# Attention and feed-forward layer on 8 cores: weight loads behind x, queries ahead of keys, first feed-forward blocks inside the last attention slots, softmax scaling by eight narrow products

### What is the reference?

```python
def attn(x, Wq, bq, Wdown, bdown, Wup, bup, Wout, bout):   # 16 heads of 64
    q = x @ Wq + bq
    kv = (x @ Wdown + bdown) @ Wup + bup                   # latent of 256
    q = q.reshape(B, T, H, Dh); k, v = jnp.split(kv.reshape(B, T, H, 2 * Dh), 2, axis=-1)
    q = apply_rope(q); k = apply_rope(k)                   # same angle for all heads of a token
    att = jnp.einsum('bthd,btgd->bthg', q, k) / sqrt(Dh)   # heads against heads, per token
    out = jnp.einsum('bthg,btgd->bthd', softmax(att), v)
    return out.reshape(B, T, D) @ Wout + bout

def ffn(x, w_gate, w_up, w_down):                          # int weights / 127, hidden 3072
    return (silu(x @ wg.T) * (x @ wu.T)) @ wd.T

x = x + layernorm(attn(layernorm(x), ...))
x = x + layernorm(ffn(layernorm(x), ...))
```

### Which lines change?

- The loads of w_v, w_k and w_q come behind the four x blocks of tile 0, w_q in two halves; w_o comes in four quarters at slots -2 to 4; constants are split and come later. The 48 weight preparation blocks start at slot -2 instead of -14, one every 2.6 slots instead of 2.8.
- For tiles 1 to 7 the query projections come earlier (slots 1 to 9) and most key projections last (slots 7 to 12); the moves and the masks of queries are issued at slots 10 and 11, those of keys at 11, 13 and 14. Tile 0 has its own order (keys first).
- qab and kab are split into one buffer for each parity, and the SBUF layout is arranged so that the first buffers of the feed-forward stage lie over attention buffers that are free in tile 7. From slot 112, the first of tile 7, the eight first feed-forward blocks are loaded, normalised, transposed as jobs F and summed, one every two slots, and the first five weight pieces are loaded.
- The softmax rows are scaled by eight VectorE products of 128x64 with a scalar per partition, in place of one product of 128x512 with a broadcast operand.
- The normalisation, the residual sum and the store of an attention block come one slot later.

```diff
-LN1_STAT = {0: 1, 1: 10, 2: 12, 3: 13}
-LN1_LOAD_AT = {0: -2, 1: 0, 2: 7, 3: 11}
-PROJ = {0: ["L0"], 1: ["L1", "Q0"], 2: ["V0", "V1", "Q1"], 3: ["K0", "K1"],
-        4: ["K2", "K3"], 5: ["V2", "V3", "Q2"], 6: ["V4", "V5", "Q3"],
-        7: ["K4", "K5"], 8: ["K6", "K7"], 9: ["V6", "V7", "Q4"], 10: ["Q5"],
-        11: ["Q6"], 12: ["Q7"]}
+LN1_STAT = {0: 0, 1: 8, 2: 10, 3: 12}
+LN1_LOAD_AT = {0: -3, 1: 3, 2: 5, 3: 7}
+PROJ = {0: ["L0"], 1: ["L1", "Q0"], 2: ["V0", "V1", "Q1"], 3: ["Q2"], 4: ["Q3"],
+        5: ["V2", "V3", "Q4"], 6: ["V4", "V5", "Q5"], 7: ["K0", "K1"], 8: ["Q6"],
+        9: ["V6", "V7", "Q7"], 10: ["K2", "K3", "K4", "K5"], 11: ["K6"], 12: ["K7"]}
+
+PROJ0 = {0: ["L0"], 1: ["L1"], 2: ["V0", "V1", "K0"], 3: ["K1", "K2"],
+         4: ["V2", "V3", "K3"], 5: ["K4", "K5"], 6: ["V4", "V5"], 7: ["K6", "K7"],
+         8: ["V6", "V7"], 9: ["Q0", "Q1"], 10: ["Q2", "Q3"], 11: ["Q4", "Q5"],
+         12: ["Q6", "Q7"]}
+
+MOVE = {"K0": (5, 11), "K1": (8, 13), "mK": (9, 14), "Q": (13, 10), "mQ": (14, 11)}
...
         out += [("X", t + 2, b) for b in range(4) if XT_SLOT[b] == s]
+    if n >= F_AT + 4 and (n - F_AT) % 2 == 0 and (n - F_AT - 4) // 2 < 8:
+        out.append(("F", 0, (n - F_AT - 4) // 2))
...
-            at = -14 + (i * 28) // 10
+            at = -2 + (i * 26) // 10
...
-                    if s == 5:
+                    if s == MOVE["K0"][T > 0]:
                         sp.wait_ge(S["a_job"], A_COUNT[JOB_AT[("K", T, 3)]])
-                        sp.dma_start(kab[0:64, par, 8:12, :], kab[64:128, par, 0:4, :]
+                        sp.dma_start(kab[par][0:64, 8:12, :], kab[par][64:128, 0:4, :]
                                      ).then_inc(S["shK0"], 16)
-                    if s == 9:
+                    if s == MOVE["K1"][T > 0]:
                         sp.wait_ge(S["a_job"], A_COUNT[JOB_AT[("K", T, 7)]])
-                        sp.dma_start(kab[0:64, par, 12:16, :], kab[64:128, par, 4:8, :]
+                        sp.dma_start(kab[par][0:64, 12:16, :], kab[par][64:128, 4:8, :]
                                      ).then_inc(S["shK1"], 16)
-                    if s == 10:
+                    if s == MOVE["mK"][T > 0]:
                         sp.wait_ge(S["shK0"], 16 * (T + 1))
                         sp.wait_ge(S["shK1"], 16 * (T + 1))
-                        sp.dma_start(kab[64:68, par, 0:8, :],
+                        sp.dma_start(kab[par][64:68, 0:8, :],
                                      cb_mask[1].rearrange("p g c t -> p (g c t)").rearrange(
                                          "p (c x) -> p c x", c=8)).then_inc(S["mkK"], 16)
-                    if s == 13:
+                    if s == MOVE["Q"][T > 0]:
                         sp.wait_ge(S["a_job"], A_COUNT[JOB_AT[("Q", T, 7)]])
                         for w in range(4):
                             gs = slice(16 * w, 16 * w + 16)
                             sp.dma_start(
-                                qab[0:64, par, gs, 8:16, :].rearrange("p g c t -> p g (c t)"),
-                                qab[64:128, par, gs, 0:8, :].rearrange("p g c t -> p g (c t)")
+                                qab[par][0:64, gs, 8:16, :].rearrange("p g c t -> p g (c t)"),
+                                qab[par][64:128, gs, 0:8, :].rearrange("p g c t -> p g (c t)")
                                 ).then_inc(S["shQ%d" % w], 16)
-                    if s == 14:
+                    if s == MOVE["mQ"][T > 0]:
+                        if T > 0:
+                            sp.wait_ge(S["p_s"], 8 * (T - 1) + 3)
                         for w in range(4):
                             gs = slice(16 * w, 16 * w + 16)
                             sp.wait_ge(S["shQ%d" % w], 16 * (T + 1))
                             sp.dma_start(
-                                qab[64:68, par, gs, 0:8, :].rearrange("p g c t -> p g (c t)"),
+                                qab[par][64:68, gs, 0:8, :].rearrange("p g c t -> p g (c t)"),
                                 cb_mask[0, :, gs, :, :].rearrange("p g c t -> p g (c t)")
                                 ).then_inc(S["mkQ%d" % w], 16)
                 if (n - 9) % 4 == 0 and 0 <= (n - 9) // 4 < NBLK:
                         sp.dma_start(xres[64 * a:64 * a + 64, B % 2, :],
...
+                if n == F_AT:
+                    sp.wait_ge(S["p_job"], FREE_JOBS)
+                    sp.wait_ge(S["p_s"], F_AT // 2)
+                if n >= F_AT and (n - F_AT) % 2 == 0 and (n - F_AT) // 2 < 8:
+                    f_load((n - F_AT) // 2)
+                if n >= F_AT + 3 and (n - F_AT - 3) % 2 == 0 and (n - F_AT - 3) // 2 < NRING:
+                    g = (n - F_AT - 3) // 2
+                    sp.wait_ge(S["pout0"], prep_stored(2 * g))
+                    sp.wait_ge(S["pout1"], prep_stored(2 * g + 1))
+                    piece(g)
...
-                    if i == 1:
+                    root(mv1[:, i % 4, :], EPS).then_inc(S["g_rs1"], 1)
+                    if i == 3:
                         gp.dma_start(w_v, wuv_r).then_inc(S["wl_v"], 16)
-                        gp.dma_start(w_q, wq_r).then_inc(S["wl_q"], 16)
                         gp.dma_start(w_k, wuk_r).then_inc(S["wl_k"], 16)
-                    if i == 3:
-                        gp.wait_ge(S["cst"], 16 * 9)
+                        for h in range(2):
+                            gp.dma_start(w_q[:, :, h * 512:(h + 1) * 512],
+                                         wq_r[:, :, h * 512:(h + 1) * 512]
+                                         ).then_inc(S["wl_q%d" % h], 16)
+                        gp.wait_ge(S["cst"], 16 * 7)
                         gp.tensor_scalar(bq8, bqr, 0.125, None, ALU.mult
                                          ).then_inc(S["g_bq8"], 1)
-                        for k in range(3):
-                            gp.dma_start(pin[:, k, :, :], ffw_r[k]).then_inc(S["pin%d" % k], 16)
-                if n == -8:
-                    gp.dma_start(w_o, wo_r).then_inc(S["wl_o"], 16)
+                if n == -4:
+                    for k in range(3):
+                        gp.dma_start(pin[:, k, :, :], ffw_r[k]).then_inc(S["pin%d" % k], 16)
+                if n in (-2, 0, 2, 4):
+                    c = n + 2
+                    gp.dma_start(w_o[:, c:c + 2, :], wo_r[:, c:c + 2, :]
+                                 ).then_inc(S["wl_o"], 16)
+                if n >= F_AT + 2 and (n - F_AT) % 2 == 0 and (n - F_AT - 2) // 2 < 8:
+                    f_root((n - F_AT - 2) // 2)
                 if (n - 13) % 4 == 0 and 0 <= (n - 13) // 4 < NBLK:
                     B = (n - 13) // 4
                     gp.wait_ge(S["v_aga"], B + 1)
...
+                elif kind == "F":
+                    pe.wait_ge(S["f_ln"], b + 1)
+                    for c in range(8):
+                        mm = pe.transpose(psbf[:, bank, c * 128:(c + 1) * 128],
+                                          xl2[:, b % 2, c * 128:(c + 1) * 128], ident)
...
-                    if q % 2 == 0:
-                        pe.wait_ge(S["mkQ%d" % (q // 2)], 16 * (T + 1))
+                    if q in (0, 2):
+                        pe.wait_ge(S["mkQ%d" % q], 16 * (T + 1))
+                        pe.wait_ge(S["mkQ%d" % (q + 1)], 16 * (T + 1))
...
+            def f_apply(F):
+                act.wait_ge(S["f_rs"], F + 1)
+                act.wait_ge(S["yl%d" % (F % 2)], 16 * (F // 2 + 1))
+                if 2 <= F < 10:
+                    act.wait_ge(S["p_job"], JOB_AT[("F", 0, F - 2)] + 1)
+                elif F >= 10:
+                    act.wait_ge(S["f_x"], F - 9)
+                act.activation(xl2[:, F % 2, :], yld[:, F % 2, :], AF.Identity,
+                               bias=mvF[:, F % 8, 3:4], scale=mvF[:, F % 8, 2:3]
+                               ).then_inc(S["f_ln"], 1)
+
...
+                if n >= F_AT + 3 and (n - F_AT - 3) % 2 == 0 and (n - F_AT - 3) // 2 < 8:
+                    f_apply((n - F_AT - 3) // 2)
...
+                elif kind == "F":
+                    l, q = divmod(FBLOCK[b], 4)
+                    ev = dve.tensor_copy(xB[:, :, :, l, q * 128:(q + 1) * 128],
+                                         psbf[:, bank, :].rearrange(
+                                             "p (j k q) -> p j k q", j=2, k=4))
...
+            def f_stats(F):
+                dve.wait_ge(S["yl%d" % (F % 2)], 16 * (F // 2 + 1))
+                stats(F, stF[:, F % 8, :], mvF[:, F % 8, :], yld[:, F % 2, :], "f_st", "f_ag")
+
+            def f_sums(P):
+                if P < 4:
+                    dve.wait_ge(S["v_job"], V_COUNT[JOB_AT[("F", 0, 2 * P + 1)]])
+                else:
+                    dve.wait_ge(S["f_xe"], 2 * P - 6)
+                q = P % 4
+                r = slice(q * 128, (q + 1) * 128)
+                B11, B12 = xB[:, 0, :, 0, r], xB[:, 0, :, 1, r]
+                B21, B22 = xB[:, 1, :, 0, r], xB[:, 1, :, 1, r]
+                dve.tensor_tensor(xS[:, 0, :, r], B21, B11, ALU.subtract)
```

(179 more changed lines are left out.)

182 lines of the change are left out of this document (36 added, 146 removed).

### Where does the old version spend its time?

How to read it: one execution, slowest core, us unless ns; L and a number is a source line. 1 busy time by engine, 2 the same in 40 slices (tenths; PEclk the granted TensorE clock), 3 DMA queues, 4 the chain that set the end, 5 groups by cost and what they waited for, 6 DMA issues and landing times.

```text
span 1734.4 us, 29572 instructions; the slowest of 8 cores (1722.0 to 1734.4 us)
## 1 busy us (share of the span) xinstructions
PE 1379.1 (80%) x9280; PEld 620.1 (36%) x9280; DVE 1148.4 (66%) x1728; ACT 669.0 (39%) x1234; POOL 576.3 (33%) x746
## 2 busy tenths in 40 slices
PE   0646968668787662299888899989899989899993
PEld 0223433333343231144333344434344434344441
DVE  1236757577666662579676777876787777788743
ACT  1334645445565441244331254432344422444312
POOL 2344546464565542357601420002500013400006
PEclk9968989888898886599999999999999999999996
DMA  9888779796697735389964774445754535854445
GB/s 172 163 177 206 163 176 212 176 230 157 170 212 170 182 120 158 118 233 237 240 224 156 245 246 149 149 134 211 250 207 149 175 136 195 260 196 152 135 152 170
DMA packets 213297, 319.33 MB, mean 184 GB/s; under 512 B 114928, under 2 KB 148720, under 8 KB 212848
## 3 DMA queue, kind: packets, MB, share of 16 engines
q1 hardware_dynamic: 202056, 292.78, 55.8%
q0 software_dynamic: 11088, 24.65, 9.5%
HBM read 258.65 MB, written 74.97 MB: 192 GB/s over the span
## 4 chain that ended last, share of the span: by engine, by line
PE 53%; DMA 14%; SPq 12%; DVE 9%; issue 5%; POOL 4%; ACT 2%; DVEq 0%; POOLq 0%; ACTq 0%
PE ps L701 27%; PE ps L761 12%; PE ps L591 5%; DMA dn_s<-poutb 4%; PE ps L584 3%; DMA qab<-cb_mask 3%; SPq L307 2%; DMA yld<-y_s 2%; SPq L264 2%; SPq L286 2%; PE ps L561 2%; DMA kab<-kab 1%; DVE hs L1052 1%; SPq L324 1%; DMA xin<-x 1%
## 5 line engine op out<-in xcount | busy, mean ns | idle before, releaser
L701 PE MATMUL ps<-xS,ring 128*128 128x512 bf16 x1920 | 462.7, 382 | 38.4 <-DVE cd L1174 18.4
L701 PEld LDWEIGHTS ps<-xS,ring 128*128 128x128 bf16 x1920 | 174.7, 98 | 295.6 <-issue 119.0
L761 PE MATMUL ps<-ring,hs 128*128 128x512 bf16 x960 | 220.3, 389 | 7.8 <-DVE hs L1052 7.8
L701 PE MATMUL ps<-xB,ring 128*128 128x512 bf16 x768 | 201.7, 386 | 0.0
L435 POOL TENSOR_SCALAR mvF<-mvF 128x1 f32<-128x1 f32 x32 | 24.6, 767 | 453.2 <-DVE mvF L943 451.8
L591 PE MATMUL ps<-w_o,aoT 128*128 128x512 bf16 x512 | 150.7, 448 | 9.1 <-ACT aoT L792 9.1
L882 ACT COPY gpost<-ps 128x512 f32<-128x512 f32 x96 | 56.2, 586 | 242.2 <-PE ps L701 240.1
L761 PEld LDWEIGHTS ps<-ring,hs 128*128 128x128 bf16 x960 | 95.2, 100 | 123.8 <-issue 20.4
L804 ACT ACTIVATE pex<-ps,nmx 128x64 bf16<-128x64 f32 x512 | 118.8, 335 | 21.4 <-DVE nmx L983 21.4
L584 PE MATMUL ps<-xlnT,w_q 128*128 128x512 bf16 x512 | 122.1, 382 | 1.4 <-DVE ob L963 1.0
L1091 DVE TENSOR_TENSOR hb<-gpost,sg 128x2048 bf16<-128x2048 f32 x44 | 111.0, 2523 | 0.0
(11 more groups left out here) (95 smaller groups left out, 2155.0 us busy)
## 6 DMA issues: line engine op xcount, KB each, us to landing
ring<-gu_s SPq DMA_DIRECT2D x96, 896.0 KB, 6.2
ring<-dn_s SPq DMA_DIRECT2D x48, 896.0 KB, 4.7
xin<-x SPq DMA_DIRECT2D x64, 256.0 KB, 6.4
xres<-x SPq DMA_DIRECT2D x64, 256.0 KB, 6.4
y_s<-ob SPq DMA_DIRECT2D x32, 512.0 KB, 5.2
yld<-y_s SPq DMA_DIRECT2D x32, 512.0 KB, 5.6
yres<-y_s SPq DMA_DIRECT2D x32, 512.0 KB, 6.2
y<-cd SPq DMA_DIRECT2D x64, 256.0 KB, 4.4
```

The source lines that it names most:

```text
L701: mm = pe.matmul(psap[:, bank, :], ring[:, g % NRING, w0:w0 + 128], rhs, start=(k == 0 and M not in ("M7", "M6")), stop=(k == 3), skip_gro ...
L761: mm = pe.matmul(psap[:, bank, :], lhsT, ring[:, g % NRING, r * 512:(r + 1) * 512], start=(c == 0 and M not in ("M7", "M6")), stop=(c == 1 ...
```

### What were the times without the change?

| quantity | value |
|---|---|
| time, median of 3 runs | 1742.79 us (1741.73 to 1751.89) |
| the profiled execution: time, span | 1735.97 us, 1734.4 us |
| spans of the 8 cores | 1722.0 to 1734.4 us |
| busy share: TensorE, VectorE, ScalarE, GpSimd | 80%, 66%, 39%, 33% |
| DMA volume, mean rate | 319.33 MB, 184 GB/s |
| TensorE's waits for the query mask (first 720 us) | 70.6 us in 8 waits, longest 10.9 |
| TensorE's waits for the transposed copies of softmax rows | 31.8 us in 27 waits |
| one feed-forward block on VectorE: statistics, copy | 2 x 682 ns + 209 ns, 675 ns |
| one sum of 128x512 into xS on VectorE | 0.41 to 1.37 us, five for each pair of blocks |

### What was predicted before the run?

TensorE was taken to bound the unchanged feed-forward stage of 1,004 us. Prologue, w_o in tile 0, tiles, seam and softmax scaling summed as 1742.8 - 22 + 4 - 46 - 50 + 4 = about 1633 us, range 1600 to 1680.

### What happened to the run time?

New time over old: 1.0116, so slower.

| | before | after |
|---|---|---|
| median time | 1744.8 us | 1766.26 us (1759.18 to 1768.59) |
| ratio | | 1.0116, 95% interval 1.0087 to 1.0146 |
| span of the profiled core | 1734.4 us (core 5) | 1757.6 us (core 1) |
| VectorE busy | 66% | 70% |
| first gate product of the feed-forward stage, mean of 8 cores | 722 us | 730 us |

The change made the kernel 1.2% slower, where 6.3% faster was forecast. The times and ratios of the experiments are those of the faster of two states of the chip, since in some executions of any of these kernels the cores of a die run some per cent longer at a lower clock.

The account below looks back on a forecast made before the run.

Parts of the forecast that it names:

- the 46 us to be won in the tiles: Tiles 1 to 7: queries ahead of keys, 64 us instead of 72 over five tiles, 6 less on tile 6: 46 less.
- its 4 us for the narrow products: Softmax scaling in the attention tiles: eight narrow products for one wide, priced at plus 4 us given VectorE's idle time.
- Prologue: Before tile 0: weights behind x, w_o and first preparation blocks later, start near 88 us instead of 110.3, 22 less.
- 4 were allowed for the weights in it: Tile 0: it then carries the load of w_o, 4 us more.
- 7 MB of weights in the queues: Before tile 0: the fourth x block lands only at 37.8 us, with 7 MB of weights in the queues.
- called the key mask small: Starts of tiles 1 to 7: with queries ahead of keys, only the small key mask is last; half a stall allowed for.
- Seam: Last output projection (665 us) to first gate product (730): eight blocks' work moved into the last tile, net 50 us less.
- the feed-forward stage, which I called untouched: Stage after attention, 1,004 us: TensorE is the bound and the change leaves it alone.
- The forecast's 0.8 to 1.6 us for a group of eight: Softmax scaling: eight narrow products may take 0.8 to 1.6 us, against 1.19 us for one 512 wide.
- The way to the other side that was named: Attention pairs: narrow products 0.4 us each beside GpSimd, 128 us on VectorE's way, ending near 1760 us; slower: 0.03.

### Why was the prediction wrong?

The forecast was 1633 us, range 1600 to 1680. Measured were 1766.26 us against 1744.8 before, 133 us above the forecast. Two steps failed above all: a slot's delay that the sum left out decided the sign, and the 46 us to be won in the tiles weren't there.

**Main cause of the slowdown: a part of the change that the sum left out.** The normalisation, the residual sum and the store of each attention block come one slot later. With these three steps put back one slot, and nothing else, the changed kernel takes 1738.3 us, a ratio of 0.9928 (0.9902 to 0.9954) to before in place of 1.0116 (1.0087 to 1.0146): the late slot alone turned a small gain into a loss, and cost about 33 us. Two things hang on it. The output buffer ob has two halves, so the projection of block B can be read into it only when the store of block B-2 has landed; that reading comes three slots behind the store's issue before, and two after. And SyncE, which issues all transfers in order, waits for the residual sum of block B-2 ahead of the load of the residual x of block B. In the tiles of the changed kernel VectorE stood 56 us for the store, 9 us before, and not at all with the three steps put back. SyncE's queue stood 121 us for that sum, 20.5 us before and 39 with the steps put back; but its waits of all kinds from 163 to 630 us add up to 185 us in the changed kernel and 191 with the steps put back. So VectorE's wait for the store is the likelier path of the two. No run held one without the other, nor moved one of the three steps alone. I had read the step in the diff and named no price for it, though in the trace of before VectorE already waits for this store three times, and one slot is 4.5 us of a tile of 72.

**The rest of the miss, by stretches.** With those three steps and the wide product both put back the kernel took 1718.51 us, a ratio of 0.9821 (0.9793 to 0.9849), and the forecast without its 4 us for the narrow products would be 1629. So about 90 us of the miss lie elsewhere. These are the profiled cores, in us, with that form as "both back"; tile 1 starts with the first product behind its masks:

| stretch | before | changed | both back | forecast of the difference |
|---|---|---|---|---|
| to the start of tile 1 | 171.2 | 163.8 | 165.8 | -22 + 4 |
| tiles 1 to 6 | 425.8 | 472.2 | 429.3 | -46 |
| last tile, to the first gate product | 133.4 | 97.5 | 93.6 | -50 |
| feed-forward stage | 1004.0 | 1024.2 | 1027.4 | 0 |

**Prologue: right in direction, 14 us instead of 22.** With the weights behind x, the last x block of tile 0 landed at 23.2 us instead of 37.8, and tile 0 started at 96.7 us instead of 110.5. TensorE then stood 17.8 us for the query masks of tile 0, which its new order puts last, against 6.2 before. Tile 0 itself took 6 us longer, where 4 were allowed for the weights in it. The forecast spoke of 7 MB of weights in the queues ahead of the fourth x block; the issues of the first 45 us carry about 5 MB of weights and constants.

**Tiles: the step that missed by most, apart from the late slot as well.** I took TensorE's waits for query masks as time that moving the queries forward would mostly free, and called the key mask small. But the key mask waits for the moves of the keys, and TensorE now waits for it about as long (us in total, times, longest). First before, with 6.2 us at tile 0 in it, then for tiles 1 to 7 with both put back:

```profile
PE ps L620 <- DMA qab<-cb_mask: 70.6, 8, 10.9
```

```profile
PE ps L658 <- DMA kab<-cb_mask: 62.4, 7, 11.2
```

That is 64.4 us in seven waits before and 62.4 in seven now. A wait that ends last at the tile's start was exchanged for another, and tiles 1 to 6 took 429.3 us against 425.8 before. A run of that form with the old order of jobs and moves measured 0.978 (0.9736 to 0.9823) against 0.9821 (0.9793 to 0.9849): the new order brought nothing, and more likely cost a few us. Whether the transfers' total (DMA share 0.85 with both put back, from 96 to 640 us) or the key chain by itself sets the floor was not tried.

**Seam: the gap went, two costs were underestimated.** The gap from the end of the last projection, 665 us, to the first gate product, 730, is gone. The last tile took 97.5 us from its masks to the first gate product (635.9 to 733.4), against 133.4 before (597.0 to 730.4): 36 us less instead of 50. And the feed-forward stage, which I called untouched, became longer, 1018 us instead of 1005 as a mean of the cores, and 1024 instead of 1004 on the profiled ones. Of these 20 us, 14 were lost in the first 24 gate and up units: 733.4 to 914.1 us, against 730.4 to 896.9. Before, GpSimd's preparation of the down weights had begun 15 us ahead of the first gate product, at 715.4; after the change it begins 18 us behind it, at 751.1, so all of it falls beside these units. TensorE's waits there for weight pieces rose by 6 us, first before, then after:

```profile
PE ps L701 <- DMA ring<-gu_s: 7.4, 4, 3.0
```

```profile
PE ps L740 <- DMA ring<-gu_s: 13.8, 7, 4.2
```

That this overlap is the cause of the longer stage is argued, not tried.

**Narrow products: I allowed 4 us and they cost 14 to 19.** With the wide product put back alone the ratio was 1.0035 (1.0009 to 1.0061) instead of 1.0116; with the early finish in both, 0.9821 instead of 0.9928. The forecast's 0.8 to 1.6 us for a group of eight is right for an undisturbed one: 1.25 us. But the mean in the changed kernel was 166.7 us / 64 = 2.6 us, since a narrow product is held up while GpSimd works. A group beside one residual sum of 2.35 us took 3.4 us, and one beside four GpSimd operations took 5.75. The Trainium skill says of this, in "SBUF — State Buffer", section "SBUF: two separate sides", that VectorE and GpSimd share a pair of ports, that a GpSimd operation or a VectorE operation in a two-port mode, whichever starts first, has it for the whole instruction, and that the other blocks fully; the traces agree, with 1.25 us alone and 1.25 + 2.35 = 3.6 against 3.4 measured beside a sum. The wide product is also held up (its mean was 1.19 us in the tiles of before, its shortest 0.67), but it enters once, whereas each of eight short instructions can meet the next GpSimd operation: in the group that took 5.75 us, four products in a row took 2.34, 1.20, 1.19 and 0.71 us, each about as long as the GpSimd operation beside it (2.37, 1.14, 1.14, 0.66). With GpSimd's preparation sums cut to 8 of 256 columns the mean of a group fell from 2.6 to 127.1 us / 64 = 2.0 us.

**The way to the other side that was named was the wrong one.** It had the narrow products cost 128 us and end at 1760. The time came out close to that by luck, in another way: those products cost 14 us in the changed kernel, 19 in the form with the early finish, and about 35 when put alone into the kernel before (1784.4 us, ratio 1.0199). With the wide product back in the changed kernel, VectorE's wait for the store rose from 56 to 106 us and the time fell only 0.8%.

With both losses taken out, the rest of the change is worth 1.8%, where 6.5% was forecast for it.

### What carries over to other kernels?

Put a price on every line of a diff that shifts a step by a slot: list what waits for it, in which buffer's turn and on which in-order queue, and compare the slack left with the slot's length. When a wait at a stage's start is to be removed, work out which transfer lands last afterwards; the gain is only the difference between the two. And a wait that shrinks is no proof that it set the time: SyncE's wait for the sum fell by 80 us here while its waits together stayed the same. One part undone that moves the time little shows little of the others: here the wide product gave 14 us back while the wait for the store doubled, so suspects need to be undone together and apart.

### What did the runs show of the hardware?

Eight VectorE products of 128x64 in bf16 take 1.25 us alone, about 0.15 us apart, though each is recorded with 0.22 to 0.23 us. So the mean of their records times eight (402 ns x 8 = 3.2 us) overstates what a group took (2.6 us). A single one took up to 2.38 us beside a GpSimd sum over 128x1024 of 2.35 us, and a group of eight 5.75 us beside four GpSimd operations that add up to 5.31. I hadn't expected that so short an instruction could be held for ten times its length; that group's end coincides with the end of GpSimd's work (352.1 us against 351.9). The GpSimd sums over 128x1024 in the changed kernel were not held up: all 32 took 2.34 to 2.39 us.
